# A vision transformer layer on one core: embedding and feed-forward over flat groups of 512 tokens instead of images of 196

**Profile.** The page is one execution under the profiler, slowest core; times in us unless marked ns, Lnnn a source line. Parts: engine busy times, 40 slices in busy tenths (PEclk is TensorE's granted clock), DMA queues, the critical chain, the costliest instruction groups (busy, mean ns, idle before and its releaser), DMA issues. The chain is left out here.

```text
span 5637.4 us, 129701 instructions
## 1 busy us (share of the span) xinstructions
PE 3242.2 (58%) x35528; PEld 2716.1 (48%) x35528; DVE 4669.0 (83%) x8202; ACT 3970.5 (70%) x10319; POOL 1691.3 (30%) x3223
## 2 busy tenths in 40 slices
PE   7999983333211111111115888887620299999998
PEld 7999971111100000000004666665420299999998
DVE  6888878888899999999998999997469766666663
ACT  3444436767799999999997999997667455555553
POOL 6777751111000000000004666664000133333331
PEclk9999985555555555555555555555555599999999
DMA  6777767777422222222223444444877511111111
GB/s 182 220 222 221 222 182 183 183 181 183 114 67 65 65 68 65 67 65 65 68 63 93 130 131 133 132 130 150 238 217 208 158 54 54 54 53 53 54 54 33
DMA packets 432209, 687.78 MB, mean 122 GB/s; under 512 B 50764, under 2 KB 324112, under 8 KB 431952
## 3 DMA queue, kind: packets, MB, share of 16 engines
q1 hardware_dynamic: 413744, 610.30, 37.4%
q10 hardware_dynamic: 18432, 77.08, 5.3%
HBM read 377.10 MB, written 310.08 MB: 122 GB/s over the span
## 5 line engine op out<-in xcount | busy, mean ns | idle before, releaser
L775 ACT ACTIVATE ex<-n_out,sc 98x196 f32<-98x196 uint8 x3072 | 1361.1, 444 | 101.5 <-DVE n_out L813 101.4
L512 PE MATMUL ps_s<-qki_in 16*98 16x196 bf16 x3072 | 217.9, 380 | 1262.5 <-DVE n_out L813 1254.1
L512 PEld LDWEIGHTS ps_s<-qki_in 16*98 16x98 bf16 x3072 | 94.6, 173 | 1385.8 <-DVE n_out L813 1369.8
L813 DVE SCALAR_TENSOR_TENSOR n_out<-ps_s,sc,max 98x1568 uint8<-98x1568 f32 x384 | 710.8, 1851 | 13.7
L957 PE MATMUL ps_at<-identb,at 98*98 98x98 bf16 x6144 | 602.5, 286 | 174.9 <-DVE at L869 122.4
L957 PEld LDWEIGHTS ps_at<-identb,at 98*98 98x98 bf16 x6144 | 540.6, 198 | 313.7 <-DVE at L869 264.1
L801 DVE TENSOR_REDUCE rowmax<-ps_s 98x8 f32<-98x1568 f32 x384 | 683.5, 1780 | 3.6 <-PE ps_s L512 3.6
L1536 ACT ACTIVATE gT<-ps_u,b 128x196 f32<-128x196 f32 x768 | 283.3, 420 | 533.4 <-PE ps_u L1472 533.4
L911 ACT ACTIVATE c_ex<-n_in,sc 98x1568 f32<-98x1568 uint8 x384 | 601.4, 1603 | 33.6 <-DMA n_in<-scratch_n 30.9
L869 DVE TENSOR_SCALAR at<-c_ex,rowsum 98x196 bf16<-98x196 f32 x1920 | 600.7, 375 | 5.5 <-ACT c_ex L911 5.5
L775 ACT ACTIVATION_READ_ACCUMULATOR ex<-n_out,sc (+1 forms) x3072 | 571.5, 186 | 0.0
(11 more groups left out here) (199 smaller groups left out, 10590.2 us busy)
## 6 DMA issues: line engine op xcount, KB each, us to landing
xp<-in_x ACTq DMA_DIRECT2D x128, 588.0 KB, 4.3
scratch_n<-n_out SPq DMA_DIRECT2D x128, 450.2 KB
n_in<-scratch_n SPq DMA_DIRECT2D x128, 450.2 KB
scratch_qk<-qk SPq DMA_DIRECT2D x128, 294.0 KB, 5.1
qkf<-scratch_qk SPq DMA_DIRECT2D x512, 73.5 KB, 3.0
scratch_qki<-qki_out SPq DMA_DIRECT2D x128, 294.0 KB, 2.5
qki_in<-scratch_qki SPq DMA_DIRECT2D x128, 294.0 KB, 2.8
scratch_ctx<-cx SPq DMA_DIRECT2D x128, 294.0 KB, 2.9
```

Source lines behind the costliest of these rows:

```text
L512: mm = nc.tensor.matmul(ps[:, 2 * j + c, 0:S], qki[32 * j:32 * j + DH, g * S + c * P:g * S + (c + 1) * P], qki[32 * j:32 * j + DH, (G + g) ...
L775: ins = nc.scalar.activation(ex[:, (par + g) % 2, k * S:(k + 1) * S], n[:, par, g, k * S:(k + 1) * S], ACT.Exp, scale=p.col("neg_s_unit", ...
L813: nc.vector.scalar_tensor_tensor(out=n[:, par, g, :].rearrange("p (n s) -> p n s", s=S), in0=ps_s[:, slot, :, 0:S], scalar=p.col("neg_s_f" ...
```

**Old kernel.**

| what | value |
|---|---|
| time, median of 3 runs | 5650.01 us (5641.12 to 5652.62) |
| profiled execution: time, span | 5639.16 us, 5637.4 us |
| busy: PE, DVE, ACT, POOL | 58%, 83%, 70%, 30% |
| DMA moved | 687.78 MB, mean 122 GB/s |
| feed-forward and embedding | PE is busy over 95% of the time, at a granted clock of 1.00 |
| scores, softmax, context | granted clock 0.5, DVE busiest |

**Task.**

```python
h = patches @ W.T + b                                # [128, 196, 192]
x = layernorm(h)
q, k, v = split(x @ fake_quant(w_in).T)              # 12 heads of 16
q, k, v = fake_quant(q), fake_quant(k), fake_quant(v)
scores = fake_quant(q @ k.T / sqrt(16))
attn = fake_quant(softmax(scores))
ctx = fake_quant(attn @ v)
y = ctx @ fake_quant(w_out).T
r = fake_quant(y) + fake_quant(x)
rn = fake_quant((r - r.mean((0, 1))) / sqrt(r.var((0, 1)) + 1e-5))
h = h + rn
t = layernorm(h)
patch_tokens = gelu(t[:, 6:] @ W1 + b1) @ W2 + b2    # hidden width 768
class_tokens = gated pair of experts for each of the 6 first tokens
out = h + concat(class_tokens, patch_tokens)
```

**Change tried.** Embedding and feed-forward loop over 49 groups of 512 tokens, whatever image they belong to, in four subgroups of 128. The scratch arrays `h0`, `lnT`, `qk`, `v` and `r` become flat over tokens, and the host lays the patches out by groups.

- Embedding: the high patches meet high and low weights side by side in one matmul of 384 columns, the low patches the high weights in one of 192; VectorE adds the two halves in two steps. ScalarE normalises (it was VectorE). The last 64 of the 192 features stand twice on the partitions, once as high and once as low part, so q, k need 3 matmuls of 512 columns for each of 3 blocks and v needs 3 of 192 for each subgroup. VectorE searches x, qk and v from SBUF.
- Scores: TensorE's wait for the tails moves from the start of an image to just before the four matmuls that read them. Loads of q, k, v have the flat layout.
- Residual: loads of `lnT` and stores of `r` have the flat layout; GpSimd keeps the class tokens' columns.
- Feed-forward: weights are loaded and split in a block of their own ahead of the loop. The first product is 5 matmuls of 512 columns for each of 6 blocks, the second as in the embedding. ScalarE evaluates GELU twice (rounded to fp32r, and in full), VectorE makes the low part from both, a block at a time.
- Experts: the class tokens' residual and layer norm are made here; `a2` is loaded here and no longer during the feed-forward.
- Context: the factor `1 - 2**-23` on one scale is gone.

```diff
+GROUP, SUB = 512, 4
 def phase_embed(p):
+    groups = p.B * S // GROUP
...
+        ps_h, ps_l = ps("ps_h", [128, 2, 512]), ps("e_ps_l", [128, 2, GROUP])
+        ps_qk, ps_v = ps("ps_qk", [128, 3, GROUP]), ps("ps_v", [128, 512])
...
+                def embed(g, q, t):
...
+                        pe.wait_ge(h_ready, 4 * g + t - 1)
+                    toks = slice(t * 128, (t + 1) * 128)
+                    for k in range(KC):
+                        nc.tensor.matmul(ps_h[:, t % 2, 0:2 * D], x_hi[:, par, k, toks],
+                                         whl[:, k].rearrange("p a e -> p (a e)"), start=(k == 0), stop=False)
+                        mm = nc.tensor.matmul(ps_h[:, t % 2, D:2 * D], x_lo[:, par, k, toks], whl[:, k, 0, :],
+                                              start=False, stop=(k == KC - 1))
+                    mm.then_inc(embedded, 1)
...
+                def queries_keys(g, q):
...
+                    for s in range(3):
...
+                        for i, (m, part) in enumerate(((0, t1_hi), (0, t1_lo), (1, t2))):
+                            mm = nc.tensor.matmul(ps_qk[:, s, :], p.win[:, m, s * 128:(s + 1) * 128], part[:, par, :],
+                                                  start=(i == 0), stop=(i == 2))
...
                     for c in range(2):
-                        for k in range(KC):
-                            for i, (xs, ws) in enumerate(((x_hi, w_hi), (x_hi, w_lo), (x_lo, w_hi))):
-                                mm = nc.tensor.matmul(ps_h[:, par, c * D:(c + 1) * D],
-                                                      xs[:, par, k * S + c * P:k * S + (c + 1) * P], ws[:, k, :],
-                                                      start=(k == 0 and i == 0), stop=(k == KC - 1 and i == 2))
...
+                        for i, (m, part) in enumerate(((0, t1_hi), (0, t1_lo), (1, t2))):
+                            mm = nc.tensor.matmul(ps_v[:, c * D:(c + 1) * D], part[:, par, toks], p.win[:, m, 2 * D:3 * D],
+                                                  start=(i == 0), stop=(i == 2))
...
-                    for s in range(4):
-                        for i, (m, part) in enumerate(parts):
-                            nc.tensor.matmul(ps_qk[:, par, s // 2, (s % 2) * S:(s % 2 + 1) * S],
-                                             p.win[:, m, s * E:(s + 1) * E], part[:, par, m * S:(m + 1) * S],
-                                             start=(i == 0), stop=(i == 3))
...
+                def normalise(g, q):
...
+                    for t in range(SUB):
+                        ins = nc.scalar.activation(ln[:, par, t, 0:D], h[:, par, t, :], ACT.Identity,
+                                                   bias=shift[:, par, t:t + 1], scale=rstd[:, par, t:t + 1])
...
+                def add(g, q, t):
...
+                    nc.vector.tensor_tensor(h[:, par, t, :], ps_h[:, t % 2, D:2 * D], bias[:], ALU.add).then_inc(h_half, 1)
+                    dve.wait_ge(h_half, 4 * g + t + 1)
+                    nc.vector.tensor_tensor(h[:, par, t, :], ps_h[:, t % 2, 0:D], h[:, par, t, :],
+                                            ALU.add).then_inc(h_ready, 1)
...
 def phase_scores(p):
...
                 def body(b, par, left):
                     pe.wait_ge(ints_ready, done(b))
-                    pe.wait_ge(tails_ready, done(b))
                     for k in range(3):
...
+                            pe.wait_ge(tails_ready, done(b))
                             for i, g in enumerate((0, 1, 2, 0)):
...
 def phase_residual(p):
...
-                    sp.dma_start(x[:, q, :], row(d["lnT"], b)).then_inc(x_loaded[q], 16)
+                    sp.dma_start(x[:, q, :].rearrange("p (m s) -> p m s", m=2),
+                                 d["lnT"].rearrange("(m p) (n s) -> n p m s", m=2, s=S)[bass.ds(b, 1)].rearrange(
+                                     "a p m s -> (a p) m s")).then_inc(x_loaded[q], 16)
...
 def phase_ffn(p):
...
+        ps_u, ps_o = ps("ps_u", [128, 3, GROUP]), ps("ps_o", [128, 2, 512])
...
+                def up(g, q):
...
+                    for f in range(FC):
...
+                        parts = ((w1a_hi, t1_hi), (w1a_lo, t1_hi), (w1a_hi, t1_lo), (w1b_hi, t2), (w1b_lo, t2))
+                        for i, (ws, xs) in enumerate(parts):
+                            mm = nc.tensor.matmul(ps_u[:, f % 3, :], ws[:, cols], xs[:, par, :],
+                                                  start=(i == 0), stop=(i == 4))
                         mm.then_inc(hidden_ready, 1)
...
+                    for t in range(SUB):
+                        if t >= 2 or not is_first(g):
+                            pe.wait_ge(o_ready, 4 * g + t - 1)
                         for f in range(FC):
...
+                            nc.tensor.matmul(ps_o[:, t % 2, 0:2 * D], gT_hi[:, par, f, toks],
+                                             w2hl[:, f].rearrange("p a e -> p (a e)"),
+                                             start=(f == 0), stop=False)
+                            mm = nc.tensor.matmul(ps_o[:, t % 2, D:2 * D], gT_lo[:, par, f, toks], w2hl[:, f, 0, :],
+                                                  start=False, stop=(f == FC - 1))
+                        mm.then_inc(down_ready, 1)
...
+                        nc.scalar.activation(gT_hi[:, par, f, :], ps_u[:, f % 3, :], ACT.Gelu, bias=b1[:, f:f + 1])
+                        nc.scalar.activation(gT[:, f % 3, :], ps_u[:, f % 3, :], ACT.Gelu, bias=b1[:, f:f + 1]
+                                             ).then_inc(gelu_ready, 1)
...
+                def body(g, q, left):
+                    following, after = (g + 1, (q + 1) % 4), (g + 2, (q + 2) % 4)
                     if left >= 2:
-                        norm(b + 2, (q + 2) % 4)
+                        residual(*after)
+                    if left >= 1:
+                        split_g(*following, 0)
+                        split_g(*following, 1)
+                    if left >= 2:
+                        norm(*after)
+                    if left >= 1:
+                        for f in range(2, FC):
+                            split_g(*following, f)
+                    combine(g, q, 0)
+                    if left >= 2:
+                        split_ln(*after)
+                    combine(g, q, 1)
                     if left >= 3:
-                        round_r(b + 3, (q + 3) % 4)
...
+                        cast_r(g + 3, (q + 3) % 4)
+                    combine(g, q, 2)
+                    combine(g, q, 3)
 def phase_experts(p):
...
+                sp.dma_start(a2[:].rearrange("p e f n -> p (e f n)"), d["a2"]).then_inc(loaded, 16)
```

More of the change, by code:

```diff
@@ L214, in _ @@
                 step(nc.vector.tensor_copy(p.wo[:].rearrange("p g e -> p (g e)"), woint[:]))
[L217 to L226, removed]
 def phase_embed(p):
-    nc, d, B = p.nc, p.dram, p.B
+    nc, d = p.nc, p.dram
+    groups = p.B * S // GROUP
+    assert groups * GROUP == p.B * S
     with ExitStack() as ctx:
@@ L288, in body @@
[L288 to L297, removed]
@@ L314, in turn @@
[L314 to L322, removed]
@@ new lines, in _, with body @@
+                pe.wait_ge(w_parts, 2)
+                for t in range(SUB):
+                    embed(0, 0, t)
+                for t in range(SUB):
+                    embed(1, 1, t)
+                    if t == 1:
+                        turn(0, 0)
+                def body(g, q, left):
+                    following, after = (g + 1, (q + 1) % 4), (g + 2, (q + 2) % 4)
+                    queries_keys(g, q)
+                    values(g, q, 0)
+                    if left >= 2:
+                        embed(*after, 0)
+                    values(g, q, 1)
+                    if left >= 2:
+                        embed(*after, 1)
+                    if left >= 1:
+                        turn(*following)
+                    if left >= 2:
+                        embed(*after, 2)
+                        embed(*after, 3)
@@ new lines, in copy_qk, with copy_v @@
+                def copy_qk(g, q):
+                    par = q % 2
+                    act.wait_ge(qk_stored[par], landed(g, par))
+                    if later(g, 2):
+                        act.wait_ge(qk_searched, g - 1)
+                    for s in range(3):
+                        act.wait_ge(qk_ready, 3 * g + s + 1)
+                        nc.scalar.copy(qk[:, par, s, :], ps_qk[:, s, :]).then_inc(qk_copied, 1)
+                def copy_v(g, q, side):
+                    par = q % 2
+                    if side == 0:
+                        act.wait_ge(v_stored[par], landed(g, par))
+                        if later(g, 2):
+                            act.wait_ge(v_searched, g - 1)
+                    act.wait_ge(v_ready, 2 * g + side + 1)
+                    nc.scalar.copy(v[:, par, 2 * side:2 * side + 2, :].rearrange("p t e -> p (t e)"), ps_v[:, 0:2 * D]
+                                   ).then_inc(v_copied, 1)
@@ new lines, in _, with body @@
```

(122 more changed lines are left out.)

843 lines of the change are left out of this document (457 added, 386 removed).

**After the run.** New time over old: 0.9544, so faster.

The changed kernel takes 5389.9 us, median of 3 runs (5389.26 to 5391.97), against 5650.01 before: ratio 0.9544, 95% interval 0.9522 to 0.9566. The forecast was 5200 us with a range of 5080 to 5320, so the direction is right and the gain is 260 us where 450 were expected.

The account below looks back on a forecast made before the run. The prediction took TensorE to bound the embedding and feed-forward before, and DMA to bound the embedding after the change. Its terms sum as 5650 - 130 - 290 - 60 + 30 = 5200 us, range 5080 to 5320.

Parts of the forecast that it names:

- The feed-forward's term: Feed-forward: near 15 us a group on TensorE, taken as 15.5, 760 us for 49 groups plus 20: 290 us saved.
- The pass prices: Embedding and feed-forward matmuls priced by columns at 0.48 ns each: 0.25 us for 512, 0.19 + 0.09 for a pair.
- The embedding's term: Embedding: TensorE about 11 us a group, DMA about 13 as the new bound, some 650 us with the start: 130 saved.
- at nearly full share allow about 13 us a group: Embedding: the same DMA bytes, already 0.76 busy at 221 GB/s, set about 13 us a group, 635 us.
- The scores' term: Scores: moving TensorE's wait for the tails was counted as 60 us saved, since DMA keeps part.
- the later wait frees at most 100 us: Scores, some 620 us: VectorE idles 31.8 of 200 us behind matmuls waiting 51.1 us for tails; at most 100 us freed.
- The small terms: Smaller DMA rows in the residual cost about 10 us, the experts' own front and exposed weight load 20.
- The way to end slower that the prediction named: Handovers within a group don't overlap: feed-forward 23 us a group, embedding 18, 5750 us in all; slower had chance 0.04.

**Why the prediction was right in direction and wrong in size.**

The main cause of the measured outcome: the feed-forward, bound by TensorE, fell from 1124 to 833 us, 291 us, and everything else lost 41 us net, in the profiled executions. With the embedding of before put back alone the kernel took 5359 us, 31 us less than the changed kernel, and the stage 836 us instead of 863, so the embedding by groups of 512 is a loss by itself. The forecast had counted 130 us for the embedding and 60 us for the scores that did not come.

- **The feed-forward's term held, 290 us forecast and 291 measured, partly by luck.** The prediction priced wider passes by their columns and took TensorE as the bound, near 15 us a group, 15.5 with the handovers; it is 16.0. It counted 1068 us before and 780 after, where the stage measures 1124 and 833 with its start and end: the two errors of 56 and 53 us cancel. The mechanism held in the main. TensorE is busy for 98% of the stage at full clock, and with each joined matmul of 384 columns cut into two of 192 on the same weights, and nothing else changed, the stage took 31 us and the kernel 27 us more. That is half of the 1.1 us a group that were added to TensorE's work; the other half filled TensorE's waits for VectorE, some 0.5 us a group, which stand behind a split of 2.07 us beside GpSimd's addition of the bias.

  The pass prices held too: a pair of 384 and 192 columns starts every 0.29 us (0.28 forecast), one of 512 every 0.234 us (0.25). From these starts one can estimate where the 291 us went. The first product took six passes of 196 columns, 0.112 us each, for each of 6 blocks of an image, 20.6 ns a token; now it takes five passes of 512 columns, 13.7 ns a token. Over 25,088 tokens that is about 170 us, some 100 of them by the width and 70 by the sixth pass. The second product took 36 passes of 192 columns, 0.09 us each, 16.5 ns a token; now it takes 24 pairs, 13.5 ns a token, about 75 us. The other 45 us lie in turns, waits, start and end. Apart from the cut of the second product, none of these was tried by itself.

- **The embedding's term failed, -130 us forecast and +27 measured.** The step that failed is that the same bytes "at nearly full share allow about 13 us a group": it took the largest of the resources as the period. No resource was full. The period was 16.4 us, DMA share 0.62, the busiest engine at 78.5%. The period is the ring that ScalarE's order makes: high part of the patches (2.8 us), copies of the turned tokens (2.1), wait until VectorE has split them and TensorE has made the first block of q and k (5.2), copies of q and k as TensorE delivers them at its low clock (3.1), values and normalisation (3.2), 16.4 together. In the kernel before, ScalarE copied the turned tokens of one image and then q and k of the image before it, so it asked for nothing it had only just handed over, and TensorE stood still before q and k for 7.8 of 400 us, against 86.1 in the kernel after. With the high part moved into ScalarE's wait the kernel took 5207.5 us, 182 less. That alone is more than the whole forecast for this stage, and with the splits reading PSUM as well the kernel took 5161.6 us and setup and embedding 637 us: the 13 us a group were no floor either. The period was then 11.7 us, TensorE was busy for 293 of 300 us, and DMA moved 298 GB/s at a share of 0.91. At 3.5 MB a group (216 GB/s for 16.4 us) the 13 us stand for some 270 GB/s; the prediction had seen 221 GB/s at 0.76.

- **A term was missing: one split of VectorE took 2.82 us instead of 0.69.** It subtracts two operands in SBUF while GpSimd reads SBUF for the low part of the patches. With both splits reading one operand from PSUM, all 49 of each took 0.68 to 0.69 us with GpSimd working as before, the period fell from 16.4 to 14.3 us and the kernel to 5288.4 us, 101 us less. The Trainium skill states this lock ("SBUF — State Buffer", section "SBUF: two separate sides"): VectorE's instructions with two SBUF inputs and GpSimd's that read SBUF share a port pair, whoever starts first holds it for its whole instruction, and the other waits. The trace agrees: GpSimd's three instructions of one group end at 503.3, 506.0 and 508.8 us, and the two splits, which had started beside the first and the second, end 0.55 us behind these, at 503.8 and 506.6 us. GpSimd's second and third take 2.8 us where the first takes 2.4, as all do with the operand in PSUM. The trace of the kernel before had shown such a thing: in its feed-forward the layer norm's scaling of 192 elements took 1.06 us where it started beside a GpSimd instruction, and 0.37 us behind it. That instruction reads only one large operand; which of its reads or writes met GpSimd's was not tried.

- **The clock came with the wait.** The granted clock fell to 0.89 over the embedding, with 0.57 in the 3.5 us of q and k right after 3.3 idle us, where passes of 512 columns started every 0.43 us. With the splits short, TensorE stood still for less, the clock was 0.97 and those passes took 0.23 us again. The splits became 2.5 us shorter and ScalarE's copies of q and k, which follow the passes, 1.2 us, but ScalarE then waited 1.6 us a group for GpSimd's inversion of the deviations, so the period fell by 2.1 us. What the clock alone cost was not tried by itself.

- **The scores' term failed, -60 us forecast and 0 measured.** The step was "the later wait frees at most 100 us": TensorE did wait 51 of 200 us for the tails, and VectorE 31.8 us for TensorE, but this was slack beside another ring. ScalarE waits for v in every image (62 of 200 us), v comes late because SyncE issues the loads of an image behind the stores of the one before, and those wait for ScalarE. With the tails' wait moved, TensorE waits for the integers, 69 us, in its place, and the stage took 647.6 us in both kernels. With the loads issued ahead of those stores, and nothing else changed, the kernel took 5296.1 us, 94 less, the stage 555.7 us, and VectorE was busy for 197.7 of 200 us. The wait for v stood in the profile of before, too, 61.4 of 200 us.

- **The small terms**: +30 us forecast for the residual's smaller rows and the experts' front, +15 measured.

- **The way to end slower that the prediction named**, handovers within a group that don't overlap, is what happened, in the embedding alone and in part: 16.4 us a group instead of the 18 that it gave. Its total of 5750 us is not the sum of its terms: 23 and 18 us a group, against 1068 and 780 us, with -60 and +30 give about 5780 us. It stood there as an unlikely case for both stages together; it should have been checked in the code for each stage by itself.

**What to carry to other kernels.**

An engine works through its instructions in order; when it hands over a product and takes the result back as its next step, it stands still for the whole way between. It was this order in the new loop, and not the size of the groups, that cost the embedding its gain. Before pricing a stage by its fullest resource, write each engine's order down and follow one group through it: the period is at least the longest way round from an instruction to its own next turn. A wait in a profile is worth its length only if it lies on that way; when one is taken off and the same idle time shows up under another releaser, look for who issues late. Work that doesn't depend on the product asked for (here a cast of the next input, or the next loads) belongs between handing over and taking back.

**What the runs showed of the hardware.**

- Two VectorE subtractions of 128x512 from SBUF took 1.05 and 2.82 us beside GpSimd subtractions of 2.4 to 2.8 us, and 0.69 without them; with one operand in PSUM they took 0.68 to 0.69 us always. In the feed-forward, where GpSimd adds the bias in one instruction of 3.43 us a group, a like split took 2.06 to 2.17 us instead of 0.68 in 48 of 49 groups. VectorE's next sum came late by it, and TensorE's next pass started 0.47 us behind the one before instead of 0.09.
- A pass of TensorE with 192 moving columns starts every 0.09 us with 98 columns of weights and every 0.11 us with 128; one of 196 columns with 128 columns of weights also every 0.11 us, one of 512 every 0.234 us, and one of 384 and one of 192 columns together take 0.287 us. The Trainium skill ("TensorE: Matmul & The Clock Gate", section "LDWEIGHTS (loading the stationary operand)") has a weight load cost its columns over 1.2 in ns; by this an estimate is 82 ns for 98 columns and 107 ns for 128. The narrow passes agree within some 8 ns: for the same 192 moving columns their pace goes with the columns of weights.
- DMA moved 298 GB/s of reads and writes together at a share of 0.91 in the embedding with both edits, and 215 GB/s at 0.93 in the scores with the loads first: a like share stood for different rates in the two stages.
